# Layer 1's experts: the first product with the weights stationary, its output already turned

### What is the reference?

```python
def _L1_ffn_ref(hidden_states, router_w, w1, b1, w2, b2):   # F = 512, H = 128, E = 8
    x = hidden_states
    router_logits = jnp.einsum('bth,eh->bte', x, router_w)
    topk_values, topk_indices = jax.lax.top_k(router_logits, 2)
    topk_weights = jax.nn.softmax(topk_values, axis=-1)
    h1 = jnp.einsum('bth,efh->btef', x, w1) + b1
    h1 = jax.nn.gelu(h1, approximate=False)
    expert_outputs = jnp.einsum('btef,ehf->bteh', h1, w2) + b2
    gather_idx = topk_indices[..., None]
    topk_expert_outputs = jnp.take_along_axis(expert_outputs, gather_idx, axis=2)
    return jnp.sum(topk_expert_outputs * topk_weights[..., None], axis=2)

x = x + _L1_attn_ref(xn, ...) + _L1_ffn_ref(xn, ...)        # xn = layernorm(x)
```

### What was edited?

The first product now has a 128x128 chunk of the expert's weights stationary and the turned rows moving, four chunks per tile, each with a bias product of its own. Its output is then already turned, so that the Gelu writes `hT` directly; the four transposes and the copy of their result are gone. For that a tile's weights are to stand at a fixed address: the SyncE queue copies the 256 KB of the tile's expert from SBUF into one of four slots, ahead of the tile. Its loop now runs over tiles, and the loads of rows and stores of outputs lie between these copies. The second product follows one step after the first instead of two, and its outputs alternate between two PSUM banks. The first batch has its own copy of the program.

```diff
--- before.py
+++ after.py
@@ -59,6 +59,10 @@
 NM_DMAS = GH
 
 BT = 4
+
+
+W_SLOTS = 4
+H1_BANKS, Y1_BANKS = (1, 2), (3, 4)
 
 
 TOP = 2
@@ -198,6 +202,8 @@
 
         room = probs[:, :, :, :].rearrange("p a b c -> p (a b c)").rearrange("p (n g w) -> p n g w", n=6, g=2)
         xg, xgT, hb, hg, hT, y_sb = (room[:, i, :, :] for i in (2, 3, 0, 1, 4, 5))
+
+        w_tile = room[:, 0:2, :, :].rearrange("p n g w -> p (n g) w")
         y_by_token = [v_all[:, :, :].rearrange("p a b -> p (a b)")[:, i * TOP * NT * D:(i + 1) * TOP * NT * D].rearrange(
             "p (r d) -> p r d", d=D) for i in range(2)]
 
@@ -272,9 +278,10 @@
             sem("wtsT_ready"), sem("wtsT_copied"), sem("b2_ready"), sem("b2_added"))
 
         rows1_loaded, y1_stored = ([sem(f"{n}{i}") for i in range(2)] for n in ("rows1_loaded", "y1_stored"))
-        xg1_turned, xgT1_ready, h1_ready, gelu_done, h1_turned, hT_ready, y1_ready, y1_copied, b1_loaded = (
+        xg1_turned, xgT1_ready, h1_ready, gelu_done, y1_ready, y1_copied, b1_loaded = (
             sem("xg1_turned"), sem("xgT1_ready"), sem("h1_ready"), sem("gelu_done"),
-            sem("h1_turned"), sem("hT_ready"), sem("y1_ready"), sem("y1_copied"), sem("b1_loaded"))
+            sem("y1_ready"), sem("y1_copied"), sem("b1_loaded"))
+        w_loaded = [sem(f"w_loaded{i}") for i in range(2)]
         b1_zeroed = sem("b1_zeroed")
         logits_saved, out_stored = sem("logits_saved"), sem("out_stored")
 
@@ -435,14 +442,31 @@
             load1(1)
             sp.wait_ge(b1_zeroed, 1)
             sp.dma_start(b1_parts[0:SPLIT, :], b1_dram).then_inc(b1_loaded, 16)
-            for k in range(N_GROUPS):
-                b = k // GROUPS
-                if k + 2 < N_GROUPS:
-                    load1(k + 2)
+            f1_flat = f1T.rearrange("p c n -> p (c n)")
+            sp.wait_ge(fT_copied, F_GROUPS)
+
+            def store_group(k):
                 sp.wait_ge(y1_copied, k + 1)
                 sp.dma_start(rows(outs_dram, k), group(y_sb, k)).then_inc(y1_stored[k % 2], 16)
-                if k % GROUPS == GROUPS - 1 and b:
-                    store_out(b - 1)
+                if k % GROUPS == GROUPS - 1 and k // GROUPS:
+                    store_out(k // GROUPS - 1)
+
+            for t in range(B * TILES):
+                if t % TILES == 0:
+                    sp.wait_ge(tiles_ready[1], t // TILES + 1)
+                if t % PACK == 0:
+                    word = sp.value_load(words[0:1, 1, t // PACK:t // PACK + 1], min_val=0, max_val=E ** PACK - 1)
+                e = (word >> (E_BITS * (t % PACK))) & (E - 1)
+                if t >= W_SLOTS:
+
+                    sp.wait_ge(h1_ready, t - W_SLOTS + 1)
+                sp.dma_start(w_tile[:, t % W_SLOTS, :], f1_flat[:, bass.ds(e * F1, F1)]).then_inc(w_loaded[t // 2 % 2], 16)
+                k = t // BT
+                if t % BT == 0 and k + 2 < N_GROUPS:
+                    load1(k + 2)
+                if t % BT == BT - 1 and k >= 1:
+                    store_group(k - 1)
+            store_group(N_GROUPS - 1)
             store_out(B - 1)
             sp.wait_ge(out_stored, 16 * B)
 
@@ -748,17 +772,12 @@
                 k = u // BT
                 if u % BT == 1 and k + 1 < GROUPS:
                     turned_rows1(b, k + 1)
-                if 1 <= u <= TILES:
-                    v = u - 1
-                    act.wait_ge(h1_turned, b * TILES + v + 1)
-                    if v >= 2:
-                        act.wait_ge(y1_ready, b * TILES + v - 1)
-                    copy(hT[:, v % 2, :], psum[:, 3 + v % 2, :]).then_inc(hT_ready, 1)
                 if u < TILES:
                     act.wait_ge(h1_ready, b * TILES + u + 1)
+
                     if u >= 2:
-                        act.wait_ge(h1_turned, b * TILES + u - 1)
-                    act.activation(hg[:, u % 2, :], psum[:, 1 + u % 2, :], ACT.Gelu).then_inc(gelu_done, 1)
+                        act.wait_ge(y1_ready, b * TILES + u - 1)
+                    act.activation(hT[:, u % 2, :], psum[:, H1_BANKS[u % 2], :], ACT.Gelu).then_inc(gelu_done, 1)
 
             def layer1(b, last):
                 for u in range(TILES + 2):
@@ -1037,7 +1056,7 @@
                     t = pe.transpose(psum[:, 0, c * P:(c + 1) * P], xg[:, k % 2, c * D:(c + 1) * D], ident[:, :])
                 t.then_inc(xg1_turned, 1)
 
-            def experts1_step(b, u, experts):
+            def experts1_step(b, u, experts, first):
 
 
                 k = u // BT
@@ -1049,37 +1068,36 @@
                     if u >= 2:
                         pe.wait_ge(gelu_done, b * TILES + u - 1)
                     e = experts[u]
-                    pe.matmul(psum[:, 1 + u % 2, :], xgT[:, k % 2, u % BT * P:(u % BT + 1) * P],
-                              f1_flat[:, bass.ds(e * F1, F1)], start=True, stop=False)
-
-                    pe.matmul(psum[:, 1 + u % 2, :], ones_bf[:, :], b1_parts[:, bass.ds(e * F1, F1)],
-                              start=False, stop=True).then_inc(h1_ready, 1)
+
+                    pe.wait_ge(w_loaded[u // 2 % 2], b * (TILES // W_SLOTS * 32) + (u // W_SLOTS + 1) * 32)
+                    for c in range(C1):
+                        dst = psum[:, H1_BANKS[u % 2], c * P:(c + 1) * P]
+                        pe.matmul(dst, w_tile[:, u % W_SLOTS, c * P:(c + 1) * P],
+                                  xgT[:, k % 2, u % BT * P:(u % BT + 1) * P], start=True, stop=False)
+                        t = pe.matmul(dst, b1_parts[:, bass.ds(e * F1 + c * P, P)], ones_bf[:, :], start=False, stop=True)
+                    t.then_inc(h1_ready, 1)
                 if u % BT == 1 and k + 1 < GROUPS:
                     turn_rows1(b, k + 1)
                 if 1 <= u <= TILES:
                     v = u - 1
                     pe.wait_ge(gelu_done, b * TILES + v + 1)
-                    if v >= 2:
-                        pe.wait_ge(hT_ready, b * TILES + v - 1)
+                    if v % BT == 0 and v >= BT:
+
+                        pe.wait_ge(y1_copied, b * GROUPS + v // BT - 1)
+                    elif v == 0 and not first:
+                        pe.wait_ge(y1_copied, b * GROUPS - 1)
+                    e = experts[v]
+                    bank = Y1_BANKS[v // BT % 2]
                     for c in range(C1):
-                        t = pe.transpose(psum[:, 3 + v % 2, c * P:(c + 1) * P], hg[:, v % 2, c * P:(c + 1) * P], ident[:, :])
-                    t.then_inc(h1_turned, 1)
-                if u >= 2:
-                    v = u - 2
-                    pe.wait_ge(hT_ready, b * TILES + v + 1)
-                    if v % BT == 0:
-                        pe.wait_ge(y1_copied, b * GROUPS + v // BT)
-                    e = experts[v]
-                    for c in range(C1):
-                        t = pe.matmul(psum[:, 5, v % BT * D:(v % BT + 1) * D], hT[:, v % 2, c * P:(c + 1) * P],
+                        t = pe.matmul(psum[:, bank, v % BT * D:(v % BT + 1) * D], hT[:, v % 2, c * P:(c + 1) * P],
                                       f2_flat[:, bass.ds(e * F1 + c * P, D)], start=(c == 0), stop=(c == C1 - 1))
                     t.then_inc(y1_ready, 1)
 
-            def layer1(b, last):
+            def layer1(b, first, last):
                 pe.wait_ge(tiles_ready[1], b + 1)
                 experts = []
                 for u in range(TILES + 2):
-                    experts1_step(b, u, experts)
+                    experts1_step(b, u, experts, first)
                     if not last:
                         layer1_step(b + 1, u)
                         if u == TILES:
@@ -1164,9 +1182,10 @@
             pe.wait_ge(fT_copied, F_GROUPS)
             turn_rows1(0, 0)
             pe.wait_ge(b1_loaded, 16)
-            with pe.Fori(0, B - 1) as b:
-                layer1(b, False)
-            layer1(B - 1, True)
+            layer1(0, True, False)
+            with pe.Fori(1, B - 1) as b:
+                layer1(b, False, False)
+            layer1(B - 1, False, True)
 
 
         @block.vector
@@ -1524,7 +1543,7 @@
                         dve.wait_ge(y1_stored[k % 2], (b * (GROUPS // 2) + k // 2) * 16)
                     else:
                         dve.wait_ge(y1_stored[k % 2], b * (GROUPS // 2) * 16)
-                    dve.tensor_copy(y_sb[:, k % 2, :], psum[:, 5, :]).then_inc(y1_copied, 1)
+                    dve.tensor_copy(y_sb[:, k % 2, :], psum[:, Y1_BANKS[k % 2], :]).then_inc(y1_copied, 1)
 
             def layer1(b, first, last):
                 route = chain(route_link[1], (b + 1) * ROUTE_LINKS[1])
```

### What does the profiler show before the change?

The page is one execution under the profiler, slowest core; times in us unless marked ns, Lnnn a source line. Parts: engine busy times, 40 slices in busy tenths (PEclk is TensorE's granted clock), DMA queues, the critical chain, the costliest instruction groups (busy, mean ns, idle before and its releaser), DMA issues.

```text
span 1429.0 us, 28156 instructions
## 1 busy us (share of the span) xinstructions
PE 1273.3 (89%) x7345; PEld 608.7 (43%) x7346; DVE 923.9 (65%) x2086; ACT 833.5 (58%) x1533; POOL 355.5 (25%) x628
## 2 busy tenths in 40 slices
PE   3788999997999989999999999788989999899990
PEld 2532222232232322232222222277867767577770
DVE  5778888886888868888888884035545344353211
ACT  2413776775677766677767777634555645456440
POOL 5321010210201201210301213013260744624404
PEclk8866999999999999999999999999999999899996
DMA  9342011101101110110120012144331322312212
GB/s 300 111 125 50 8 18 25 32 9 42 34 12 20 40 42 2 39 24 2 39 41 5 13 56 86 40 115 127 102 91 35 97 63 64 94 48 66 82 46 66
DMA packets 87841, 82.63 MB, mean 58 GB/s; under 512 B 10543, under 2 KB 70247, under 8 KB 87143
## 3 DMA queue, kind: packets, MB, share of 16 engines
q1 hardware_dynamic: 77980, 63.79, 17.0%
q0 software_dynamic: 8192, 16.79, 3.9%
q10 hardware_dynamic: 1536, 0.43, 0.1%
HBM read 42.53 MB, written 35.70 MB: 55 GB/s over the span
## 4 chain that ended last, share of the span: by engine, by line
PE 66%; issue 10%; DVE 8%; ACT 6%; POOL 3%; DMA 3%; SPq 2%; DVEq 1%; ACTq 0%; POOLq 0%
PE psum L897 15%; PE psum L872 13%; PE psum L925 13%; PE psum L1074 5%; PE psum L1052 4%; DVE mpart L1360 4%; PE psum L1065 2%; PE psum L971 2%; POOL v_all L553 2%; PE psum L1107 2%; SPq L374 2%; ACT probs L666 1%; DMA ring<-nmT 1%; PE psum L907 1%; ACT oT L656 1%
## 5 line engine op out<-in xcount | busy, mean ns | idle before, releaser
L1360 DVE TENSOR_REDUCE mpart<-psum 128x1 f32<-128x512 f32 x1024 | 637.3, 684 | 93.2 <-PE psum L872 92.1
L666 ACT ACTIVATE probs<-psum 128x512 f32<-128x512 f32 x1024 | 540.7, 602 | 227.0 <-PE psum L925 226.3
L872 PE MATMUL psum<-ring 128*128 128x512 bf16 x1024 | 402.7, 394 | 16.8 <-DVE mpart L1360 15.2
L925 PE MATMUL psum<-ring 128*128 128x512 bf16 x1024 | 388.7, 385 | 22.7 <-issue 9.7
L897 PE MATMUL psum<-probs,v_cur 128*9 128x512 f32 x2048 | 267.1, 595 | 6.4 <-ACT oT L656 6.3
L925 PEld LDWEIGHTS psum<-ring 128*128 128x128 bf16 x1024 | 99.1, 98 | 271.8 <-ACT probs L666 177.7
L486 POOL TENSOR_TENSOR pool_pause<-ident 128x1 f32<-128x1 f32 x172 | 34.8, 202 | 710.5 <-DVE mx L1367 657.8
L682 ACT ACTIVATE probs<-psum 128x512 f32<-128x512 f32 x168 | 98.0, 595 | 145.8 <-PE psum L1065 88.8
L872 PEld LDWEIGHTS psum<-ring 128*128 128x128 bf16 x1024 | 100.3, 98 | 181.9 <-DVE mpart L1360 129.5
L553 POOL DMA_INDIRECT v_all<-outs_dram,row_of x128 | 126.0, 984 | 185.0 <-DMA outs_dram<-probs 140.9
L1074 PE MATMUL psum<-ring,probs 128*128 x768 | 110.6, 287 | 2.8 <-DVE probs L1527 2.8
(11 more groups left out here) (204 smaller groups left out, 1066.4 us busy)
## 6 DMA issues: line engine op xcount, KB each, us to landing
ring<-qk_parts_dram SPq DMA_DIRECT2D x192, 64.0 KB
probs<-rows_dram SPq DMA_DIRECT2D x48, 256.0 KB, 3.0
outs_dram<-probs SPq DMA_DIRECT2D x48, 256.0 KB, 2.4
qk_parts_dram<-attn SPq DMA_DIRECT2D x8, 768.0 KB, 3.5
rows_dram<-ring SPq DMA_DIRECT2D x4, 1024.0 KB, 7.6
v_cur<-v_all SPq DMA_DIRECT2D x4, 576.0 KB, 4.2
x_sb<-_attn_hidden_states_dram SPq DMA_DIRECT2D x4, 512.0 KB, 7.6
rows_dram<-ring SPq DMA_DIRECT2D x4, 512.0 KB, 7.8
```

The costliest lines, as they stand in the source:

```text
L666: act.activation(probs[:, step % PSLOTS, h, :], psum[:, S_BANK + n % S_RING, :], ACT.Exp).then_inc(exp_done, 1)
L872: pe.matmul(psum[:, A_BANK + j % A_RING, :], ring[:, g, 0, h, q0:q0 + P], ring[:, g, 1, h, kh * BANK:(kh + 1) * BANK], start=True, stop=Tr ...
L925: pe.matmul(psum[:, S_BANK + n % S_RING, :], ring[:, g, 1, h, s * P:(s + 1) * P], ring[:, g, 0, h, half * QH:(half + 1) * QH], start=True, ...
L1360: return dve.tensor_reduce(mpart[:, y % 2, kh, h, qt:qt + 1], psum[:, A_BANK + j % A_RING, :], AX.X, ALU.max).then_inc(amax_done, 1)
```

### How long did it take before?

| | us |
|---|---|
| median of 3 executions | 1429.65 (1428.2 to 1430.83) |
| span of the profiled execution | 1429.0 |
| PE busy over the span | 1273.3 (89%) |
| stretch 1080 to 1140: PE busy, of 60 us | 57.70 |
| stretch 1080 to 1140: PEld busy | 43.72 |
| stretch 1080 to 1140: ACT busy | 37.67 |
| stretch 1080 to 1140: DVE busy | 21.47 |
| stretch 1080 to 1140: DMA share, GB/s | 0.25, 73 |

### Faster or slower?

Slower: a run takes 4.7% more time than it did.

The kernel takes 1497.23 us (median of 4 executions, 1493.28 to 1501.05) for 1430.24 us before (4 executions): ratio 1.0469, 95% interval 1.0437 to 1.0500. It is slower by 67 us. The profiled execution took 1501.05 us, with a span of 1499.3 us.

What follows compares the result with a forecast made beforehand. The prediction took TensorE to set the pace in layer 1, with new stops behind a SyncE row load: 42 + 3 - 16 = 29 us slower, 1459 us, 8 times in 10 between 1440 and 1477; slower 0.85.

Steps and rivals of the forecast that it cites:

- The long stops: SyncE queue: copies for tiles 17 up wait behind the next batch's row load; TensorE stands about 14 us, three batches, 42.
- The rest of the queue: Layer-1 stage: some 3 us more for a cold start of the copies and a lower clock after the stops.
- The gain of the step: TensorE's layer-1 step: transposes go, chunked first product comes; gains 0.06 us or more, taken as 0.15, 14 over 96 tiles.
- the shorter pipeline: Layer-1 stage: the shorter pipeline may give 2 us more, beside the 14 us from the steps.
- the forecast's 16: Layer-1 stage: the gain set against the stops; standing alone, it would give 1414 us.

### Why was the prediction wrong?

**Main cause.** The order of one in-order DMA queue. On the SyncE queue the copies of weights stand behind the load of the next batch's first rows, which waits for GpSimd's scatters; TensorE stops for 15.2, 15.7 and 14.5 us at tile 16 of the three batches that have a next one. With nothing changed but the place of that load and the one after it, both moved behind the batch's last copy, the kernel took 1447.3 us instead of 1497.2: 50 of the 67 us. TensorE's waits for copies fell from 68.1 to 20.8 us with it.

**The long stops: right.** The prediction named this load, this tile and the pair of tiles 16 and 17, and gave 14 us per batch, 42 in all. The trace has 45.4 us.

**The rest of the queue: mis-sized.** For a cold start of the copies and a lower clock after the stops the forecast had "some 3" us. The trace has 22.7 us of further stops: 5.1 us of cold start, and stops of 3 to 4 us at the start of later batches, where a copy stands behind a row load that waits up to 12.5 us for the turning of a row group, and at their tile 8, right behind an output store that itself waits, up to 9.7 us, for VectorE. The forecast had checked one load of the queue, not each wait that a copy passes. Behind the first long stop, from 1141 to 1147 us, the clock was granted at 0.50, the lower level of 1.2 GHz, so that a chunk's two matmuls spread over 0.74 us instead of 0.44. With all copies issued by ScalarE on its own queue, behind no row load or store, the kernel took 1435.9 us, 11.3 less again than with the two loads moved, and TensorE's waits for copies fell from 20.8 to 6.2 us. About 5 of the 11.3 us lie ahead of the experts of layer 1, whose start moved from 1066.9 to 1061.7 us; how the rest divides was not separated.

**The gain of the step: failed.** The step of the forecast was that "a step gains 0.06 us or more; I take 0.15, over 96 tiles 14 us", and 2 from the shorter pipeline. It counted weight loads and columns alone. For those it was good: quiet steps fell from 2.41 to 2.22 us. But a step now has eight products whose address comes from a register, for six before, and a step of the last batch took 2.87 us. With no copies but the first four (later tiles compute with the weights that lie in their slot, the same amount of work) the kernel took 1428.3 us for 1428.8 before, no gain; with constant addresses for the four bias products on top it took 1408.7 us, and its last-batch steps 2.22 us. From the start of the experts of layer 1 to the end (the product with b2 of the first batch to the last instruction) the profiled executions took 371.6 us before, 363.7 without the later copies and 347.3 with the constant addresses. So the addresses of the bias products took 16.5 us there, and of the forecast's 16 about 8 were left. The Trainium skill, page "Advanced Engine Details and Errata", section "Sequencer Loop", says that a sequencer passes engine instructions to a queue and executes control instructions itself. The traces agree in so far as each bias product with a register address has three such instructions recorded with it. Steps are 2.22 us shortly behind long runs of other matmuls and 2.87 us where steps follow steps; that the queue is still filled in the first case is an inference that no run tested.

In the run without the later copies TensorE's waits for ScalarE and VectorE in that stretch were down from 18 to some 8 us, which fits the shorter pipeline but was not tested by itself.

**The start of the experts: a term not in the forecast.** The changed kernel began the product with b2 of the first batch at 1065.96 us, for 1057.43 us before: 8.5 us of work ahead of every changed matmul, which the forecast put at nothing. The run without the later copies began it 8.3 us late, and that undid its gain of 8 us. With the longer program of the first batch alone, in the kernel before, it began at 1057.10 us, so that is not the cause. Some 4 us go with a lower clock in two stretches of layer 0; the cause stays open.

**The copies themselves: taken at nothing, cheap beside the stops.** Against the run with the first four alone, all 96 of them, issued by ScalarE, cost 7.7 us between medians. From the start of the experts to the end the profiled executions differ by 13.3 us (377.1 for 363.7). The run with four copies also lacks TensorE's wait for a copy in each step, so what the copying alone costs is not shown.

**The sum.** 42 + 3 - 16 = 29 us was forecast. Between runs: 50 us from the two loads, 11.3 from the rest of the SyncE queue, 7.7 from the copies, -0.6 from the turned product: 68.4, for 67.0 between the medians of the kernels themselves (the median of before was 1.4 us lower among the runs that were compared). Each of these differences holds a part of the late start too. From the start of the experts to the end, in one profiled execution of each kernel, the same four are 52.1, 4.2, 13.3 and -7.9 us, 61.8 together before rounding, and the late start adds 8.5 to make the 70.3 us between these executions.

### What carries over to other kernels?

Before a transfer that the pacing engine needs is put on a queue, list every wait that stands ahead of it there and when each ends; a load that waited up to 6.3 us without harm before made stops of about 15 us once weights stood behind it. Count products with a register address per step, not only columns and weight loads: with register addresses instead of constant ones, the four bias products cost a step with nothing beside it 0.56 us, more than the 0.43 us of the four transposes that went. And compare the start of the changed stage too before a difference between two kernels is put down to the stage: here it moved by 4 to 10 us.

### What did the runs show of the hardware that was not expected?

- Four bias products with register addresses instead of constant ones lengthened a step of TensorE by 0.56 us (2.22 to 2.78), 0.14 us each on average, with the clock granted at 1.00 and with the same matmuls.
- 96 copies of 256 KB within SBUF, about 25 MB in some 330 us, cost 7.7 us between medians beside all other traffic when they had a queue of their own; in one profiled execution of each kernel the stage was 13.3 us longer with them.
- The work ahead of layer 1's experts, which is untouched, took 4 to 10 us longer in the profiles of all five kernels with the turned product. TensorE's longer program for the first batch did not do that by itself. In the three latest the clock was granted at 0.90 from 300 to 350 us and 0.91 from 500 to 560 us, for 0.93 and 0.94 in the others; the cause is open.
